# Attention head loop: the second query tile's probabilities split in SBUF and transposed by DMA

### Which function is being tuned?

```python
x = x + attn_a(layernorm(x)); x = x + ffn(layernorm(x))
# attn_b, on layernorm(x):
scores = einsum('bhqd,bhkd->bhqk', q, k) * attn_scale
probs = softmax(where(causal, scores, -inf))
out = einsum('bhqk,bhkd->bhqd', probs, v)
x = x + out.transpose(0, 2, 1, 3).reshape(b, s, h * d_v) @ w_proj
x = x + ffn(layernorm(x))
```

### What does the change do?

For heads 0 to 14 the second tile's probabilities are split while they still have queries on partitions: ScalarE copies 128x1024 float32 to float16 (rows_hi), VectorE subtracts for rows_lo, and the sync engine issues one DMA transpose for each of the two, 256 KB each, straight into p_hi and p_lo. TensorE keeps the transposes of the first tile (4 blocks), and all 12 of the last head. The values are multiplied two heads behind the scores instead of one, so p_hi, p_lo and r_sum have three slots. The second tile's scores have two sets of two banks, used in turn; PSUM is cut into three pairs and two single banks. The float32 probabilities lie in the space of w_proj, and the float16 rows in free space of the same tensor.

```diff
-        L.pair = [ctx.enter_context(nc.psum_tensor(f"pair{i}", [P, 2, BANK], F32)) for i in range(2)]
-        L.one = [ctx.enter_context(nc.psum_tensor(f"one{i}", [P, BANK], F32)) for i in range(4)]
-        L.banks = [L.pair[0][:, 0, :], L.pair[0][:, 1, :], L.pair[1][:, 0, :], L.pair[1][:, 1, :]] + \
-                  [b[:, :] for b in L.one]
+        L.pair = [ctx.enter_context(nc.psum_tensor(f"pair{i}", [P, 2, BANK], F32)) for i in range(3)]
+        L.one = [ctx.enter_context(nc.psum_tensor(f"one{i}", [P, BANK], F32)) for i in range(2)]
+        L.banks = [pair[:, n, :] for pair in L.pair for n in range(2)] + [b[:, :] for b in L.one]
...
-        r_sum = sb("r_sum", [P, 2, NOWN])
+        PT = 3
+        r_sum = sb("r_sum", [P, PT, NOWN])
         FIRST = TPB
         BLOCKS = TPB + HALF
-        probs = sb("probs", [P, 2, BLOCKS * P])
-        p_hi = sb("p_hi", [P, 2, BLOCKS, P], F16)
-        p_lo = sb("p_lo", [P, 2, BLOCKS, P], F16)
+        probs = L.w_proj.rearrange("p h n -> p (h n)")[:, 0:2 * BLOCKS * P].rearrange("p (h n) -> p h n", h=2)
+        p_hi = sb("p_hi", [P, PT, BLOCKS, P], F16)
+        p_lo = sb("p_lo", [P, PT, BLOCKS, P], F16)
...
+        rows_hi, rows_lo = (L.o[:, n:n + S].bitcast(F16).rearrange("p (h k) -> p h k", h=2)
+                            for n in (NOWN * H * RKV, NOWN * H * RKV + S))
...
-        s_b = [L.banks[2].unsqueeze(1), L.pair[0][:, :, :]]
-        q_b = L.banks[3]
-        pt_b = L.banks[4:7]
+        s_b = [[L.banks[4].unsqueeze(1)] * 2, [L.pair[0][:, :, :], L.pair[1][:, :, :]]]
+        q_b = L.banks[5]
+        pt_b = [L.banks[0], L.banks[1], L.banks[6]]
         o_b = L.banks[7]
...
+        LAST = H - 1
+        on_pe = lambda h: (GROUPS - 1,) if h < LAST else (0, 1, GROUPS - 1)
+        counted = lambda h, g: h + 1 + (on_pe(h).index(g) if h == LAST else 0)
+        turns = lambda h: 16 * (h // 2 + 1)
...
+            for h in range(LAST):
+                at = slice(0, TPB)
+                if h >= PT:
+                    sp.wait_ge(pv_done, NOWN * (h - PT + 1))
+                for rows, turned, rows_done, signal in ((rows_hi, p_hi, rows_hi_done, hi_turned),
+                                                        (rows_lo, p_lo, rows_lo_done, lo_turned)):
+                    sp.wait_ge(rows_done, h + 1)
+                    sp.dma_start_transpose(turned[:, h % PT, at, :], rows[:, h % 2, :]).then_inc(signal[h % 2], 16)
...
+            def probs_rows_lo(h):
+
+                dve.wait_ge(rows_hi_done, h + 1)
+                if h >= 2:
+                    dve.wait_ge(lo_turned[h % 2], turns(h - 2))
+                nc.vector.tensor_tensor(rows_lo[:, h % 2, :], probs[:, h % 2, 0:S], rows_hi[:, h % 2, :], ALU.subtract
+                                        ).then_inc(rows_lo_done, 1)
...
             for h in range(1, H):
-                probs_lo(h - 1, 0)
-                if h >= 2:
-                    sum_output(h - 2)
                 whole_half(h)
                 masked_half(h, 1)
-                probs_lo(h - 1, 1)
+                probs_rows_lo(h - 1)
                 masked_half(h, 0)
-                probs_lo(h - 1, 2)
+                probs_lo(h - 1, GROUPS - 1)
+                if h >= 3:
+                    sum_output(h - 3)
                 invert_sums(h - 1)
-            for g in range(GROUPS):
-                probs_lo(H - 1, g)
-            invert_sums(H - 1)
+            for g in on_pe(LAST):
+                probs_lo(LAST, g)
+            invert_sums(LAST)
+            sum_output(H - 3)
...
             def exps(h, i):
                 act.wait_ge(max_done[i], h + 1)
+                if h == 0:
+                    act.wait_ge(absorbed.c_products, absorbed.NG)
                 if h >= 2:
-                    act.wait_ge(pt_done, group(h - 2, groups_of[i][-1]) + 1)
-                src = s_b[i]
+                    act.wait_ge(*((pt_done, h - 1) if i == 0 else (rows_lo_done, h - 1)))
+                src = s_b[i][h % 2]
...
+            def probs_rows_hi(h):
+
+                act.wait_ge(exp_done[1], h + 1)
+                if h == 0:
+                    act.wait_ge(absorbed.m_products, absorbed.NG)
+                if h >= 2:
+                    act.wait_ge(hi_turned[h % 2], turns(h - 2))
+                nc.scalar.activation(rows_hi[:, h % 2, :], probs[:, h % 2, 0:S], ACT.Copy).then_inc(rows_hi_done, 1)
...
             for h in range(H):
-                if h >= 1:
-                    probs_hi(h - 1, 0)
                 for i in (0, 1) if h == 0 else (1, 0):
+                    if h >= 1 and i == 0:
+                        probs_hi(h - 1, GROUPS - 1)
                     exps(h, i)
                 if h == 0:
                     absorbed.keep_outputs_hi(act, absorbed.NG - 1)
-                probs_hi(h, 1)
+                if h < LAST:
+                    probs_rows_hi(h)
                 if h + 2 < H:
                     copy_query(h + 2)
-            probs_hi(H - 1, 0)
+            for g in on_pe(LAST):
+                probs_hi(LAST, g)
...
-                if h >= 1:
-                    pe.wait_ge(exp_done[i], h)
+                if h >= 1 and i == 0:
+                    pe.wait_ge(exp_done[0], h)
+                elif h >= 2:
+                    pe.wait_ge(exp_done[1], h - 1)
                 own = slice(i * P, (i + 1) * P)
                 terms = ((q_hi, k_hi), (q_hi, k_lo), (q_lo, k_hi))
                 for a in (a for a in halves if a <= i):
                     for n, (q, keys) in enumerate(terms):
-                        mm = nc.tensor.matmul(s_b[i][:, a, :], q[:, h % 2, own], keys[:, a * CH:(a + 1) * CH],
+                        mm = nc.tensor.matmul(s_b[i][h % 2][:, a, :], q[:, h % 2, own], keys[:, a * CH:(a + 1) * CH],
...
             def turn_probs(h, i):
                 pe.wait_ge(exp_done[i], h + 1)
                 for g in groups_of[i]:
-                    if h >= 1:
-                        pe.wait_ge(p_lo_done, group(h - 1, g) + 1)
+                    if i == 1:
+                        pe.wait_ge(exp_done[1], h)
+                    elif h >= 1:
+                        pe.wait_ge(p_lo_done, h)
+                    else:
+                        pe.wait_ge(early_q_lo_done, EARLY)
...
+                if i == 1 and h < LAST:
+                    pe.wait_ge(hi_turned[h % 2], turns(h))
+                    pe.wait_ge(lo_turned[h % 2], turns(h))
                 for k in range(last + 1):
-                    if k % PER == 0:
-                        pe.wait_ge(p_lo_done, group(h, groups_of[i][k // PER]) + 1)
+                    if k % PER == 0 and (i == 0 or h == LAST):
+                        pe.wait_ge(p_lo_done, counted(h, groups_of[i][k // PER]))
 
                     for n, (pr, w) in enumerate(((p_hi, 2 * RKV), (p_lo, RKV))):
-                        mm = nc.tensor.matmul(dst[:, 0:w], pr[:, h % 2, first_block[i] + k, :], v16[:, k, 0:w],
+                        mm = nc.tensor.matmul(dst[:, 0:w], pr[:, h % PT, first_block[i] + k, :], v16[:, k, 0:w],
...
             for h in range(H):
                 if h >= 1:
@@ -1684,12 +1729,13 @@
                     scores(h, 0)
                 if h + 2 < H:
                     query(h + 2)
-                if h >= 1:
-                    values(h - 1, 1)
-                turn_probs(h, 1)
-                if h >= 1:
-                    values(h - 1, 0)
-            turn_probs(H - 1, 0)
+                if h >= 2:
+                    values(h - 2, 1)
+                    values(h - 2, 0)
+            turn_probs(LAST, 1)
+            turn_probs(LAST, 0)
+            values(H - 2, 1)
+            values(H - 2, 0)
```

More of the change, by code:

```diff
@@ L1180, in latent_attention_and_ffn @@
         pt_done, p_hi_done, p_lo_done = sem("pt_done"), sem("p_hi_done"), sem("p_lo_done")
+        rows_hi_done, rows_lo_done = sem("rows_hi_done"), sem("rows_lo_done")
+        hi_turned, lo_turned = ([sem(f"{n}{i}_turned") for i in range(2)] for n in ("hi", "lo"))
         pv_done, r_sum_done, o_summed, o_kept = (sem(n) for n in ("pv_done", "r_sum_done", "o_summed", "o_kept"))
@@ L1206, in latent_attention_and_ffn @@
         PER = BANK // P
-        group = lambda h, g: GROUPS * h + g
         groups_of = [(GROUPS - 1,), tuple(range(GROUPS - 1))]
         first_block = (FIRST, 0)
+        LAST = H - 1
+        on_pe = lambda h: (GROUPS - 1,) if h < LAST else (0, 1, GROUPS - 1)
+        counted = lambda h, g: h + 1 + (on_pe(h).index(g) if h == LAST else 0)
+        turns = lambda h: 16 * (h // 2 + 1)
         own_ffn = OwnFfn(L, norm, x_added, kq, ctx)
@@ L1216, in latent_attention_and_ffn @@
         y_b, late_b = pt_b[0:NOWN], pt_b[NOWN]
-        turned_early = lambda n: L.pair[n][:, :, :].rearrange("p a (k n) -> p (a k) n", n=P)[:, 0:KO - 1, :]
+        turned_early = lambda n: L.pair[1 + n][:, :, :].rearrange("p a (k n) -> p (a k) n", n=P)[:, 0:KO - 1, :]
         turned_late = late_b[:, 0:NOWN * P].rearrange("p (t n) -> p t n", n=P)
@@ L1267, in keep_output @@
```

(41 more changed lines are left out.)

### Where does the old version spend its time?

One profiled execution on the slowest core, in us unless ns is written; L12 is line 12 of the kernel. 1 busy time (PEld: TensorE's weight loads), 2 busy tenths in 40 slices (PEclk: granted clock), 3 DMA queues, 4 the chain that ended last, 5 costly groups with the idle time before them and its releaser, 6 DMA issues.

```text
span 244.5 us, 4774 instructions; the slowest of 8 cores (240.5 to 244.5 us)
## 1 busy us (share of the span) xinstructions
PE 226.8 (93%) x1715; PEld 198.4 (81%) x1715; DVE 168.1 (69%) x424; ACT 132.5 (54%) x285; POOL 86.9 (36%) x156
## 2 busy tenths in 40 slices
PE   6789992888999999999999899999999999999995
PEld 5569881777788888796886789988899988789794
DVE  3555378697667356658698688788888788885453
ACT  2445570354643323244564777776777776783252
POOL 4317596064010002601657354445554443201100
PEclk9799997799999999999999999999999999999999
DMA  6976683000797000000000000000000000000001
GB/s 148 235 212 169 150 193 68 0 1 3 218 222 249 0 3 0 1 0 4 0 0 3 1 3 0 3 1 0 3 3 0 4 1 0 4 3 0 0 3 43
DMA packets 23095, 11.92 MB, mean 49 GB/s; under 512 B 12704, under 2 KB 23072, under 8 KB 23072
## 3 DMA queue, kind: packets, MB, share of 16 engines
q1 hardware_dynamic: 23072, 11.62, 18.6%
HBM read 11.36 MB, written 0.26 MB: 48 GB/s over the span
## 4 chain that ended last, share of the span: by engine, by line
PE 16%; DVE 15%; issue 13%; ACT 8%; DVEq 0%; POOLq 0%; POOL 0%
DVE pair L1347 5%; ACT b_probs L1495 4%; DVE b_half_min L1338 4%; ACT b_p_hi L1505 3%; DVE b_o_raw L1369 2%; PE one L1700 2%; PE pair L1569 2%; PE pair L1091 2%; PE one L757 2%; PE one L1100 2%; DVE b_p_lo L1355 2%; PE one L1091 1%; PE pair L770 1%; PE pair L1616 1%; PE pair L1558 1%
## 5 line engine op out<-in xcount | busy, mean ns | idle before, releaser
L1616 PE MATMUL pair<-b_kq 128*128 128x512 f32 x144 | 41.3, 411 | 0.0
L1355 DVE TENSOR_TENSOR b_p_lo<-one,b_p_hi 128x512 f16<-128x512 f32 x48 | 33.0, 690 | 11.9 <-ACT b_p_hi L1505 11.8
L1505 ACT ACTIVATE b_p_hi<-one 128x512 f16<-128x512 f32 x48 | 26.9, 595 | 18.7 <-PE one L1627 18.7
L1495 ACT ACTIVATE b_probs<-pair,b_neg_max 128x512 f32<-128x512 f32 (+1 forms) x32 | 28.9, 902 | 0.5 <-DVE b_neg_max L1347 0.4
L1627 PE MATMUL one<-ident,b_probs 128*128 128x128 f32 x192 | 27.1, 277 | 1.0 <-ACT b_probs L1495 1.0
L1616 PEld LDWEIGHTS pair<-b_kq 128*128 128x128 f32 x144 | 24.7, 189 | 3.4
L165 POOL TENSOR_TENSOR ln_var_eps<-ln_mv,eps 128x1 f32<-128x1 f32 (+3 forms) x13 | 2.6, 199 | 62.8 <-DVE ln_mv L158 62.7
L1627 PEld LDWEIGHTS one<-ident,b_probs 128*128 128x128 f32 x192 | 21.6, 140 | 4.0 <-ACT b_probs L1495 1.5
L1643 PE MATMUL one<-b_v,b_p_hi 128*128 128x128 f16 x192 | 20.9, 221 | 0.5 <-DVE b_o_raw L1369 0.3
L1643 PE MATMUL one<-b_v,b_p_lo 128*128 128x64 f16 x192 | 19.9, 193 | 0.0
L1258 POOL CAST b_kq<-b_q_raw 128x256 fp32r<-128x256 f32 x14 | 5.6, 397 | 37.5 <-ACT b_q_raw L1486 37.5
(11 more groups left out here) (236 smaller groups left out, 632.7 us busy)
## 6 DMA issues: line engine op xcount, KB each, us to landing
wide<-in_w_proj SPq DMA_DIRECT2D x1, 2048.0 KB, 15.5
wide<-in_w_dq_nope_t SPq DMA_DIRECT2D x1, 1536.0 KB, 9.1
x_res<-in_x SPq DMA_DIRECT2D x3, 256.0 KB, 7.4
wide<-in_gate_t SPq DMA_DIRECT2D x2, 320.0 KB, 6.9
wide<-in_up_t SPq DMA_DIRECT2D x2, 320.0 KB, 4.5
wide<-in_down_t SPq DMA_DIRECT2D x1, 640.0 KB, 5.6
w_dk<-in_w_dk_nope_t SPq DMA_DIRECT2D x1, 512.0 KB, 8.7
w_dv<-in_w_dv_t SPq DMA_DIRECT2D x1, 512.0 KB, 9.8
```

The source lines that it names most:

```text
L1355: nc.vector.tensor_tensor(p_lo[:, h % 2, blocks, :], pt_b[g].rearrange("p (k n) -> p k n", n=P), p_hi[:, h % 2, blocks, :], ALU.subtract). ...
L1495: nc.scalar.activation(probs[:, h % 2, at].rearrange("p (a w) -> p a w", w=BANK), src, ACT.Exp, scale=-1.0, bias=neg_max[:, h % 2, i:i + 1 ...
L1505: nc.scalar.activation(p_hi[:, h % 2, blocks, :], pt_b[g].rearrange("p (k n) -> p k n", n=P), ACT.Copy).then_inc(p_hi_done, 1)
L1616: mm = nc.tensor.matmul(s_b[i][:, a, :], q[:, h % 2, own], keys[:, a * CH:(a + 1) * CH], start=(n == 0), stop=(n == len(terms) - 1))
```

### How fast was the old version?

| | |
|---|---|
| time, median of 3 | 245.11 us (245.04 to 246.5) |
| the profiled execution, slowest core | span 244.5 us (cores 240.5 to 244.5) |
| TensorE (PE) busy | 226.8 us, 93% |
| VectorE (DVE) busy | 168.1 us, 69% |
| ScalarE (ACT) busy | 132.5 us, 54% |
| GpSimd (POOL) busy | 86.9 us, 36% |
| slowest core's mean granted TensorE clock | 0.979 of full speed |
| head loop | from about 134 us to about 213 us of the span |

### Did it help?

Run time went up by 10.5%.

The kernel after takes 270.94 us (median of 4, 270.3 to 272.56) against 245.3 us before: 1.105 times as long (95% interval 1.1013 to 1.1095), 25.6 us slower, where 238 us was forecast.

The account below looks back on a forecast made before the run. The prediction took TensorE to bound the head loop; taking eight transposes a head off it would give 4.45 us a head. Sum: 245.1 - 10.5 + 3 = 237.6, predicted as 238.0 us, range 232 to 252.

Parts of the forecast that it names:

- What bounds the head loop before: Head loop before: TensorE busy for all of 30 us at full clock, VectorE 24.5 us, ScalarE 23.1 us; 5.2 us a head.
- The new time of a head: Head loop after: 4.45 us a head instead of 5.2, from TensorE's floor of about 4.3 us and VectorE near 4.1 us.
- hand-offs: Head loop after: passing work between three engines that are all nearly full, included in the 4.45 us a head.
- The end: After the steady heads: about 3 us lost, as the last transposed head's values wait for a late DMA, more values behind.
- a wait for the last DMA: At the kernel's end: values of the last transposed head wait for a DMA issued late; with values queued behind, about 3 us.
- The transposes by DMA: Head loop, DMA queue: at 3 us each, 6 us a head, about 259 us in all; slower by over 1% given 0.28.
- the break-even: Head loop: the old pace of a head returns only when a DMA transpose takes about 6 us to land.
- The wide subtraction: VectorE, each head: one subtraction of twice the width, perhaps 1.2 us, replaces two of 0.69 us.
- 10.5 us gained in 14 heads: Head loop: 14 steady heads at 4.45 us instead of 5.2 us save 10.5 us.

### Why was the prediction wrong?

The forecast was 238.0 us, faster by 7 us; the change made the kernel 25.6 us slower.

- **What bounds the head loop before.** The forecast read TensorE as the bound, busy 30.0 us in 30 at 5.2 us a head. That was right, and so was the relief: with everything of the change kept and only VectorE's sum of the output moved to an earlier place (called the mended kernel from here on) a head takes 4.40 us, shorter by 0.8 us.
- **The new time of a head: the step that failed.** The forecast took the pace from the engines' own work, 4.3 us for TensorE and 4.1 for VectorE, plus hand-offs, 4.45 us. As bare work this was close: in the mended kernel VectorE's turn takes 4.40 us and is the bound. But the forecast looked at each engine's sum and not at the ring that the new order closes. In both kernels the products of the values go into one bank of PSUM, so TensorE may start a head's values only when VectorE has summed those of the head before. Before the change that sum stood second in VectorE's turn, ahead of all work on the new scores, and it was done about 2.1 us before TensorE wanted the bank (149.7 against 151.8 us). The change puts it last but one (`sum_output(h - 3)` behind `probs_lo(h - 1, GROUPS - 1)` in the diff), behind the minimum, both masks, the wide subtraction and p_lo of the new head, and TensorE's next scores stand behind the values. The steps run one after the other, 4.45 us of VectorE, 1.19 us of values, 0.8 us of scores: 6.5 us a head, with TensorE idle about 2.3 us of it.
- **The main cause of the measured outcome is that place of the sum.** Moved to the head of VectorE's turn, with everything else of the change kept (the mended kernel), the kernel took 236.5 us, 34.5 us less than 270.9 and 3.8% less than before (ratio 0.9621, interval 0.9586 to 0.9656), at 4.40 us a head. Moved to the end of VectorE's turn in the kernel before, with nothing else changed, it took 266.8 us instead of 245.9, at 6.70 us a head.
- **The size of the loss.** 14 heads from half_min to half_min took 91.1 us against 72.8, 18.3 us. From the third on, ten of the heads lasted 6.5 to 6.7 us; two lasted 8.1 us, in stretches of 6 us with a mean clock of 0.72 and 0.74, while the loop's granted clock before was 1.00. These two cost about 3 us more than the others (an estimate: 2 x 1.5). The first two of the 14, in which no sum has to be waited for yet, took 4.16 and 4.82 us; in the first of them TensorE has no values to multiply either.
- **The end.** The forecast gave back 3 us there; it lost 7.9 us (19.7 against 11.8). The same cause is in it: TensorE waited 2.71 and 2.13 us there for a sum, the second time because the sum that frees the bank for the second-last head's values stood behind the three p_lo of the last head. TensorE's clock had fallen too (mean 0.72 and 0.75 in the two stretches of 6 us from 230 us, 1.00 before the change). With the sum moved here too, the stretch took 13.6 us, 1.8 us more than before; the runs do not part the shares of the order and the clock. The forecast's reason for its 3 us, a wait for the last DMA, shows in the mended kernel as 0.7 us.
- **The transposes by DMA, named as the strongest way to a slower kernel.** They were not it. 256 KB land in 2.7 to 2.8 us (median), where 4.3 us was allowed and 6 us would have been the break-even. The forecast feared that two transposes of 3 us each would take 6 us a head; in the mended kernel two are issued in every 4.40 us though their median landing times, 2.9 and 2.7 us, add up to 5.6 us: the second is under way before the first has landed, and the two times do not add. With the DMAs left out and constants in their place the kernel took 271.3 us against 270.9, and with the sum moved as well 235.9 us against 236.5. The Trainium skill, page "SBUF — State Buffer", section "Who interferes with whom", says that DMA has ports of its own and never contends with a compute engine; these two pairs of runs agree, within 0.6 us.
- **The wide subtraction.** Taken as 1.2 us, it took 1.22 us in most heads of the mended kernel and 1.42 us on average in the change as made.
- **What the terms were worth.** The sum of the terms, 10.5 us gained in 14 heads less 3 us at the end, is close to what the mended kernel shows: 10.8 us gained (72.8 to 62.0) and 1.8 us lost. So the gain was sized about right (one term, 3 us at the end, was too large); the order that the diff spells out does not let it happen.

### What carries over to other kernels?

When a change moves work to a later turn, write down for each buffer that is used again who frees it, where that release stands in its engine's fixed order, and what stands ahead of it; then add the times around the ring. A release of 0.4 us cost about 2 us a head here (6.5 against 4.40 us), and 1.5 us in the kernel before (6.70 against 5.2), because it stood behind work that waits for the engine that the release would free. In the profile such a ring shows as two engines that wait for each other by turns while none is full (here 19.9 and 19.4 us of 30), and the fix that was measured is to place the release where its input is already there.

### What did the runs show of the hardware?

GpSimd's subtraction of 128x256 for the query's low part (L1260 before, L1276 after) took 0.73 us before and 0.74 us after, but a median of 1.66 us in the kernel with the sum moved. There it starts while VectorE's wide subtraction with both inputs in SBUF (L1379) is running. The timeline of that kernel:

```profile
166.74 1.22 DVE L1379 TENSOR_TENSOR wide<-wide 128x1024 f16<-128x1024 f32 x1
...
166.89 1.67 POOL L1276 TENSOR_TENSOR b_kq<-b_q_raw,b_kq 128x256 fp32r<-128x256 f32 x1
```

It ends 0.6 us after VectorE's instruction, a little less than its own length of 0.74 us, as if it had stood still in between. Where a GpSimd subtraction of that size starts first, VectorE's instruction is the longer one. So it is in 8 of the 15 heads of the change as made, where it took 1.53 to 1.55 us against 1.22 us:

```profile
181.93 0.74 POOL L1261 TENSOR_TENSOR b_mh_lo<-m_absorbed,b_mh_hi 128x256 fp32r<-128x256 f32 x1
```

```profile
182.20 1.55 DVE L1379 TENSOR_TENSOR wide<-wide 128x1024 f16<-128x1024 f32 x1
```

The page "SBUF — State Buffer" of the Trainium skill, section "Who interferes with whom", describes this: a VectorE instruction with two SBUF inputs contends with a GpSimd instruction that reads SBUF, for one port pair that is an exclusive lock, and the order of issue decides which of them blocks. The rows agree. With the sum moved and no DMA transposes the same subtraction takes 1.65 us on average, so the DMAs have no part in it.

A DMA transpose of 128x1024 float16 inside SBUF landed in a median of 2.7 to 2.9 us with the whole loop running beside it, on all 8 cores, and with the sum moved two of them were issued in every 4.4 us.
